# Plain fp32 operands in the local projections and in the gathered attention of a three-stage encoder block

### Which function is being tuned?

```python
def local_attn(x, Wqkv, Wout):            # x is layer-normed; 8 heads of 64, windows of 64
    qkv = x @ Wqkv.T                      # 256 -> 3 * 512
    q, k, v = jnp.split(qkv, 3, axis=-1)
    ...
def heavy_attn(xq, ctx, scores_kv, gamma, Wq, Wkv, Wout, null_kv):   # 128 and 256 gathered rows
    xq = _rms(xq, gamma); ctx = _rms(ctx, gamma)
    q = xq @ Wq.T; k, v = split(ctx @ Wkv.T)          # 8 heads of 64
    v = v * scores_kv
    k = concatenate([null_k, k]); v = concatenate([null_v, v])
    attn = softmax(q @ k.T * SCALE)                   # 128 x 257 for each head
    return (attn @ v) @ Wout.T
out = null_q everywhere; out[selected rows] = heavy * sq; out = out + light
```

### Which lines change?

The local projections and all products of the third stage take plain fp32 operands, one matmul instead of three. The splits (high part by ScalarE, low part by VectorE or GpSimd) go. In the third stage the scores of two heads stand in the two row halves of TensorE; the attention is normalised before its transposes; the values are the stationary operand, so that its output comes out transposed, two heads in the two column halves; the null value enters by one more product with a prepared `nw`; the order of the tiles and the engines that take them are new, and the last normalisation moves from VectorE to ScalarE.

```diff
-    ("ga 0 gather", "S 0 heads", "S 1 heads", "skv 0 gather", "ga 1 gather", "T 0 heads", "S 2 heads"),
-    ("T 1 heads", "S 3 heads", "O 0 heads", "oT 0 final"),
...
+    ("S 0 heads", "S 1 heads", "ga 0 gather", "O 2 final"),
+    ("T 3 final", "nT 0 final", "skv 0 gather", "ga 1 gather"),
+    ("S 2 heads", "S 3 heads", "O 3 final", "q 0 gather"),
+    ("T 0 heads", "k 0 gather", "hv 0 final"),
+    ("S 4 heads", "S 5 heads", "O 0 heads", "sc 0 final"),
+    ("T 1 heads", "sc 1 final", "k 1 gather"),
+    ("S 6 heads", "S 7 heads", "O 1 heads", "v 0 gather"),
+    ("T 2 heads", "v 1 gather"),
...
-            nc.tensor.matmul(out_, a(LO), b(HI), start=start, stop=False)
-            nc.tensor.matmul(out_, a(HI), b(LO), start=False, stop=False)
-            return nc.tensor.matmul(out_, a(HI), b(HI), start=False, stop=stop)
...
 elif kind == "xl":
-    nc.scalar.activation(xl32[:, n, :], b, ACT.Identity, bias=lnb[:, n:n + 1], scale=lnw[:, n:n + 1]).then_inc(c_act, 1)
-    act.wait_ge(*taken(f, name))
-    nc.scalar.activation(xlT[:, HI, n, :], xl32[:, n, :], ACT.Copy).then_inc(s_xhi, 1)
+    ins = nc.scalar.activation(xlT[:, n, :], b, ACT.Identity, bias=lnb[:, n:n + 1], scale=lnw[:, n:n + 1])
...
-    nc.vector.tensor_tensor(xlT[:, LO, n, :], xl32[:, n, :], xlT[:, HI, n, :], ALU.subtract).then_inc(s_xlo, 1)
...
 elif kind == "lp" and n < 2 * M2:
-    pe.wait_ge(s_xlo, 2 * (prevs + 1))
+    pe.wait_ge(*taken(f, "xl 1"))
     for c in range(C):
-        ins = product(b, lambda part: wl[:, part, c, n * P:(n + 1) * P], lambda part: xlT[:, part, c, :], c == 0, c == C - 1)
+        ins = nc.tensor.matmul(b, wl[:, c, n * P:(n + 1) * P], xlT[:, c, :], start=c == 0, stop=c == C - 1)
...
-nc.gpsimd.tensor_copy(nsplit[:, HI, :, :], norm[:, par, :, :]).then_inc(h_nhi, 1)
-nc.gpsimd.tensor_tensor(nsplit[:, LO, :, :], norm[:, par, :, :], nsplit[:, HI, :, :], ALU.subtract).then_inc(h_split, 1)
...
+def divide(j, f, of):
+    g, pair, slots = f - (j == 3), slice(2 * j, 2 * j + 2), 2 * (j % 2)
+    dve.wait_ge(*taken(g, "S", 2 * j + 1))
+    link(nc.vector.reciprocal(rech[:, pair], sumh[:, pair]))
+    for r in range(2):
+        nc.vector.tensor_scalar(ph[:, slots + r, 0:NKV], ph[:, slots + r, 0:NKV], rech[...], None, ALU.mult)
+    nc.vector.tensor_tensor(pn[:, of, pair], ph[:, slots:slots + 2, NKV:NKV + 1], rech[:, pair], ALU.mult)
...
 # TensorE, third stage
-    ins = product(b[:, 0:NKV + 2], lambda part: qh[r:r + D2, par, part, n // 2, :], lambda part: kh[r:r + D2, par, part, n // 2, :], True, True)
+    for r in range(2):
+        nc.tensor.matmul(into[r][:, 0:NKV + 1], qh[D2 * r:D2 * r + D2, par, n // 2, :], kh[D2 * r:D2 * r + D2, par, n // 2, :], start=True, stop=True)
...
-    for s in range(2):
-        ins = nc.tensor.matmul(b[:, 0:W2H], pTh[:, n % 4, s * P:(s + 1) * P], vh[:, par, s, n, :], ...)
+    for s in range(2):
+        for r in range(2):
+            h = 2 * n + r
+            ins = nc.tensor.matmul(b[D2 * r:D2 * r + D2, 0:NQ], vh[:, of, s, D2 * h:D2 * (h + 1)],
+                                   pTh[:, n % 2, (2 * r + s) * P:(2 * r + s + 1) * P], ...)
...
-    for part in (LO, HI):
-        for t in range(T):
-            ins = nc.tensor.matmul(b[:, 0:NSEL], nsplit[:, part, t, n * P:(n + 1) * P], oh[:, t, :], ...)
+    for t in range(T):
+        ins = nc.tensor.matmul(b[:, 0:NSEL], norm[:, 1 - par, t, n * P:(n + 1) * P], oh[:, t, :], ...)
...
 # k, v, hv: product(...) -> one matmul on xa, whk, whv, who; sc: two matmuls -> one; oT: gone
+    nc.tensor.matmul(b[:, 0:E], pnT[:, :], nw[:, :], start=True, stop=False)
+    for j in range(M2):
+        ins = nc.tensor.matmul(b[:, 0:E], oaT[:, j, :], who[:, j, :], start=False, stop=j == M2 - 1)
```

More of the change, by code:

```diff
@@ L30 @@
 M2 = IN2 // P
-W2H = D2 + 1
 MASKED = -1.0e9
@@ L288, in block_kernel @@
             rs = sb1("rs", [P, 2, T])
-            wl = sb1("wl", [P, 2, C, 3 * IN2], F32R); wlo = sb1("wlo", [P, M2, E])
+            wl = sb1("wl", [P, C, 3 * IN2]); wlo = sb1("wlo", [P, M2, E])
             qkl = sb1("qkl", [P, 2 * M2, S])
-            xlT = sb1("xlT", [P, 2, C, S], F32R)
+            xlT = sb1("xlT", [P, C, S])
             parts = sb1("parts", [P, 2, S], F32R)
@@ L758, in _ @@
                                                              suml[:, 2 * n:2 * n + 2, :].rearrange("p h j -> p (h j)")).then_inc(s_lrec, 1)
[L759 to L764, removed]
                                     if "prev" in has and (m, k) == (2, 0):
@@ L857, in tile @@
                                     for c in range(C):
-                                        ins = product(b, lambda part: xlT[:, part, c, t * P:(t + 1) * P],
-                                                      lambda part: wl[:, part, c, 2 * IN2:], c == 0, c == C - 1)
+                                        ins = nc.tensor.matmul(b, xlT[:, c, t * P:(t + 1) * P], wl[:, c, 2 * IN2:], start=c == 0, stop=c == C - 1)
                                 elif kind == "S":
@@ L976, in sem3 @@
                 return step_sems2[-1]
[L977 to L981, removed]
+            whq, whk, whv = (sb3(n, [P, C, IN2]) for n in ("whq", "whk", "whv")); who = sb3("who", [P, M2, E])
@@ L1031, in _ @@
                     def _(act):
[L1033 to L1038, removed]
+                        act.wait_ge(h_nw, 1)
+                        nc.scalar.activation(nw[:, :], PS[:, 2, 0:E], ACT.Copy)
                         act.wait_ge(r_key, 1)
@@ L1098, in _ @@
                                        allow_small_or_imprecise_dtypes=True).then_inc(h_init, 1)
-                        nc.gpsimd.memset(vh[:, :, :, :, D2:W2H], 1.0).then_inc(h_init, 1)
-                        nc.gpsimd.memset(nv_b[:, :, D2:W2H], 1.0).then_inc(h_init, 1)
-                        nc.gpsimd.memset(null_col[:, :, 1:2], 0.0).then_inc(h_zero, 1)
-                        pool.wait_ge(h_zero, 1)
+                        nc.gpsimd.memset(nv_blk[:, :, :], 0.0).then_inc(h_zero, 1)
+                        nc.gpsimd.memset(pn[:, :, :], 0.0).then_inc(h_zero, 1)
+                        pool.wait_ge(h_zero, 2)
                         pool.wait_ge(h_w, 16 * 7)
-                        for n, (src, dst) in enumerate(zip(w_in, (whk, whv, who))):
-                            pool.wait_ge(h_whi, n + 1)
-                            nc.gpsimd.tensor_tensor(dst[:, LO, :, :], src[:, :, :], dst[:, HI, :, :], ALU.subtract)
+                        for m in range(M2):
+                            for a in range(2):
+                                nc.gpsimd.tensor_copy(nv_blk[D2 * a:D2 * (a + 1), m, 2 * m + a:2 * m + a + 1],
+                                                      nv_col[D2 * a:D2 * (a + 1), m:m + 1]).then_inc(h_blk, 1)
+                        pool.wait_ge(h_blk, H2)
                         for par in range(2):
-                            pool.wait_ge(h_whi, 4 + par)
-                            nc.gpsimd.tensor_tensor(kh[:, par, LO, :, NKV:NKV + 2], null_col[:, :, :],
-                                                    kh[:, par, HI, :, NKV:NKV + 2], ALU.subtract)
+                            nc.gpsimd.tensor_copy(kh[:, par, :, NKV:NKV + 1], null_col[:, :, :]).then_inc(h_init, 1)
                     @block.tensor
                     def _(pe):
+                        pe.wait_ge(h_w, 16 * 7)
+                        pe.wait_ge(h_blk, H2)
+                        for m in range(M2):
+                            ins = nc.tensor.matmul(PS[:, 2, 0:E], nv_blk[:, m, :], who[:, m, :], start=m == 0, stop=m == M2 - 1)
+                        ins.then_inc(h_nw, 1)
                         pe.wait_ge(r_slot, 2)
@@ L1162, in _ @@
                             if "onehot" in has:
-                                if before(f - 1, "onehot") and f > 1:
-                                    sp.wait_ge(h_split, before(f - 1, "onehot"))
+                                if had(f, "gather"):
+                                    sp.wait_ge(h_full, full(f - 1, "ga", 1))
                                 sp.dma_start(norm[:, par, :, :].rearrange("p t e -> p (t e)"),
@@ L1252, in _ @@
                                     if kind == "T":
-                                        ins = nc.scalar.activation(pTh[:, n % 4, :], b[:, 0:NKV], ACT.Copy)
+                                        ins = nc.scalar.activation(pTh[:, n % 2, :], b, ACT.Copy)
+                                    elif kind == "nT":
+                                        ins = nc.scalar.activation(pnT[:, :], b[:, 0:NQ], ACT.Copy)
+                                    elif kind == "ga":
+                                        ins = nc.scalar.activation(xa[:, n, :], b[:, 0:NSEL], ACT.Copy, scale=gam[:, n:n + 1])
+                                    elif kind == "k":
+                                        ins = nc.scalar.activation(kh[:, 1 - par, 2 * n:2 * n + 2, 0:NKV],
+                                                                   b.rearrange("p (m s) -> p m s", s=NKV), ACT.Copy)
```

(103 more changed lines are left out.)

168 lines of the change are left out of this document (52 added, 116 removed), and 6 rows, old and new, of the table HEAVY_TILES.

### Where does the old version spend its time?

How to read it: one execution, slowest core, us unless ns; L and a number is a source line. 1 busy time by engine, 2 the same in 40 slices (tenths; PEclk the granted TensorE clock), 3 DMA queues, 4 the chain that set the end, 5 groups by cost and what they waited for, 6 DMA issues and landing times. The chain is left out here.

```text
span 4880.6 us, 76833 instructions
## 1 busy us (share of the span) xinstructions
PE 4339.8 (89%) x27192; PEld 2672.7 (55%) x27192; DVE 3103.3 (64%) x6175; ACT 2532.9 (52%) x5407; POOL 1289.9 (26%) x1367
## 2 busy tenths in 40 slices
PE   3799999999999999999999999999998529999998
PEld 1355555555555555555555555555554318888887
DVE  3566666666666666666666666666663466766665
ACT  0355555555555555555555555555566524444443
POOL 1022222222222222222222222222222114344433
PEclk8899999999999999999999999999999759999998
DMA  3222222121222212122211222211110011222221
GB/s 108 75 64 70 72 62 66 62 62 62 69 67 66 65 62 62 62 65 74 62 62 62 68 70 68 66 62 62 59 39 14 15 38 64 65 73 76 73 65 61
DMA packets 192662, 307.38 MB, mean 63 GB/s; under 512 B 40416, under 2 KB 80288, under 8 KB 192288
## 3 DMA queue, kind: packets, MB, share of 16 engines
q1 hardware_dynamic: 192288, 302.48, 19.8%
HBM read 182.52 MB, written 117.70 MB: 62 GB/s over the span
## 5 line engine op out<-in xcount | busy, mean ns | idle before, releaser
L695 DVE TENSOR_REDUCE nmax<-PS 128x2 f32<-128x1024 f32 x1024 | 1252.3, 1223 | 705.8 <-PE PS L950 705.4
L584 ACT ACTIVATE probs<-PS 128x1024 f32<-128x1024 f32 x1024 | 1048.0, 1023 | 565.8 <-PE PS L937 562.3
L531 POOL TENSOR_TENSOR pl_own<-pl_own,recl 128x768 f32<-128x768 f32 x192 | 281.5, 1466 | 1183.2 <-DVE recl L757 1183.2
L937 PE MATMUL PS<-qs,ks 50*128 50x512 f32 x2048 | 517.5, 502 | 28.8 <-ACT probs L584 25.8
L804 PE MATMUL PS<-probs,vx 128*17 128x512 f32 x4096 | 540.8, 600 | 0.0
L950 PE MATMUL PS<-ks,qs 48*128 48x512 f32 x2048 | 441.7, 426 | 65.2 <-DVE nmax L695 47.0
L563 ACT ACTIVATE pl_own<-PS,nml 128x256 f32<-128x256 f32 (+1 forms) x768 | 337.1, 450 | 111.0 <-DVE nml L706 64.5
L937 PEld LDWEIGHTS PS<-qs,ks 50*128 50x128 f32 x2048 | 192.4, 185 | 362.8 <-issue 255.5
L912 PE MATMUL PS<-qk,vl 128*64 128x256 f32 (+3 forms) x2560 | 229.0, 325 | 95.7 <-ACT qk L624 95.4
L912 PEld LDWEIGHTS PS<-qk,vl 128*64 128x64 f32 x2560 | 190.5, 139 | 216.8 <-ACT qk L624 192.3
L205 PE MATMUL PS<-xlT,wl 128*128 128x512 f32 x512 | 224.7, 439 | 68.1 <-DVE xlT L763 68.1
(11 more groups left out here) (232 smaller groups left out, 8977.0 us busy)
## 6 DMA issues: line engine op xcount, KB each, us to landing
parts_d<-parts SPq DMA_DIRECT2D x256, 256.0 KB, 2.0
qs<-parts_d SPq DMA_DIRECT2D x768, 64.0 KB, 2.2
ks<-parts_d SPq DMA_DIRECT2D x768, 64.0 KB, 2.2
xT_s<-in_xT_dram SPq DMA_DIRECT2D x32, 512.0 KB, 3.7
xn<-in_x_dram SPq DMA_DIRECT2D x32, 512.0 KB, 3.8
norm_d<-xn SPq DMA_DIRECT2D x32, 512.0 KB, 2.6
light_d<-x SPq DMA_DIRECT2D x32, 512.0 KB, 3.2
norm<-norm_d SPq DMA_DIRECT2D x32, 512.0 KB, 4.9
```

The costliest lines, as they stand in the source:

```text
L531: nc.gpsimd.tensor_tensor(wide, wide, recl[:, h, 0:3].rearrange("p (j a) -> p j a", a=1) .broadcast_to([P, 3, 2 * P]), ALU.mult).then_inc( ...
L584: nc.scalar.activation(probs[:, 2 * (n % 3):2 * (n % 3) + 2, :], PS[:, 2:4, :], ACT.Exp).then_inc(s_p, 1)
L695: nc.vector.reduce_max(top[:, u // 2 % 4, u % 2, :], PS[:, 0:2, :], AX.X, negate=True).then_inc(s_max, 1)
L937: ins = nc.tensor.matmul(PS[:, 2 + a, :], ks[par][rows, slot, t * P:(t + 1) * P], qs[par][rows, slot, :], start=True, stop=True)
```

### How fast was the old version?

| | before |
|---|---|
| time, median of 3 runs | 4892.42 us (4885.9 to 4897.87) |
| the profiled execution | 4882.3 us, span 4880.6 us |
| mean granted TensorE clock | 0.965 |
| PE busy | 4339.8 us (89%) |
| PEld busy | 2672.7 us (55%) |
| DVE busy | 3103.3 us (64%) |
| ACT busy | 2532.9 us (52%) |
| POOL busy | 1289.9 us (26%) |
| PE busy from 80 to 3550 us (first stage) | 3212.5 of 3470 us |
| PE busy from 3900 to 4860 us (third stage, with the end of the middle one) | 825.4 of 960 us |

### Did it help?

Change in run time: +3.3%.

The changed kernel takes 5051.37 us (median, 5049.37 to 5055.3) against 4889.16 us for the kernel before beside it: a ratio of 1.033 with a 95% interval of 1.0312 to 1.0348. It is slower by 162 us, where 88 were forecast, and lies above the range.

What follows compares the result with a forecast made beforehand. TensorE was taken to bound both changed stages, so the sum was of its time: 4892 + 47 (projections) + 40 (third stage), about 4979 us. It predicted 4980 us, range 4915 to 5045 us, with chance 0.85 of slower by over 0.3%.

Steps and rivals of the forecast that it cites:

- The projections cost +115 us and give back a wait of 68 us, net +47: First stage: twelve plain fp32 tiles a sequence cost 0.3 us more each; the 68.1 us wait for xlT's low part goes.
- the way to the other side: Both stages: freed ScalarE and VectorE remove 100 us or more of TensorE gaps, near 4870 us; faster by over 0.3%: 0.09.
- gathers +2.4 us a phase, k and v +1.3: Third stage, per sequence: two gathering tiles go from 1.57 to 2.8 us each, +2.4; four k and v tiles add 1.3.
- Scores -2.4 us a phase through the row halves: Third stage, per sequence: overlapping row halves cut scores from about 0.55 us a head to about 0.24, -2.4 us.
- Output, scatter and slot scores +1.7 us a phase: Third stage, per sequence: output projection, scatter and slot scores in plain fp32 together add about 1.7 us.
- Values and lost transposes -1.7 us, short waits unchanged: Third stage, per sequence: stationary values and lost transposes give back about 1.7 us, an estimate; short ScalarE waits may shrink or return.
- Sum +1.3 us a phase: Third stage: net of all its terms per sequence of about 26 us, +1.3 us, about +40 us over the stage.
- the two failed terms: Third stage, per sequence: scores -2.4 us through row halves, and output projection, scatter and slot scores about +1.7 us.

### Why the direction was right and the size was not

The main cause of the loss is what was forecast: one plain fp32 matmul holds TensorE longer than the fp32r matmuls on split operands that it replaces (three of them, or two where one operand is exact). A tile of 128x512 with two chunks took 1.59 us as six fp32r matmuls and takes 1.91 us as two fp32 ones; a gathering tile of 384 columns took 1.57 us as eight fp32r matmuls and takes 2.78 us as four fp32 ones. TensorE bounds both stages, so this is paid in time: with the projections alone in plain fp32 the kernel took 4931.0 us against 4884.3, and with the gathers and slot scores alone 5007.9 us. By its parts, in the traces: some 46 us are the projections, 99 us the gathers and slot scores at full clock (third stage 965.1 us against 865.8 with these alone plain and the slot scores at 128 columns), 34 us a granted clock that falls in the third stage, and -6 us all the rest; the sum of 173 us stands against 167 measured, and the start of the kernel alone differs by 10 us between the two traces.

For the cost of a product the Trainium skill, page "FP8 and Floating Point Precision", section "TensorE Precision Notes", says that true fp32 takes four passes through the array. The trace agrees: 512 fp32 columns cost 1.81 us / 2 = 0.91 us inside a run of tiles, four times the 0.23 us at which fp32r matmuls of 512 columns start. In the projections three passes became four; in the gathers, where the one-hot operand had needed no split, two became four.

Step by step:

- **The projections cost +115 us and give back a wait of 68 us, net +47.** The direction and the wait were right: 68.1 us for the low part of the operand before, 1.0 us after. That the net came out, +47 us by the medians with the projections alone in plain fp32, is luck in part. The rows give 1.92 - 1.59 = 0.33 us a tile, which is 127 us; rounding it to 0.3 left 12 us out. And a gain was missed: in the kernel before, the granted clock fell to half for 3.4 us behind 10 of 26 such waits (from 300 to 3600 us), and such a sequence took 116.9 us instead of 115.4. With plain projections it never fell in that stretch. That is some 15 us, and 127 - 67 - 15 = 45. That the wait brought the clock down is read from the rows: no run took the wait away and kept the split products.
- **The freed ScalarE and VectorE could remove further gaps of TensorE (named as the way to the other side).** They did not: the waits for qk and nmax were 95.4 and 47.0 us before and are 95.6 and 48.1 us with the whole change.
- **Third stage, gathers +2.4 us a phase, k and v +1.3.** Right: +2.5 (5.54 us against 3.04) and +1.2. (At the rate of the 1.92 us tile a gathering tile would take 2.88 us and not the 2.8 that I wrote; it takes 2.78.)
- **Scores -2.4 us a phase through the row halves.** This term failed. It gave -1.4. Two of the eight heads overlapped in row halves before already, since their tiles stood side by side in the order (the "x2" in the score rows behind the first gathering tile meant just that: two heads in 0.56 us, 4320.55 to 4321.11 us), so the old cost was 7 x 0.56 = 3.9 us and not 8 x 0.55. And a pair of halves costs 0.63 us by itself where I had put 0.48, taken from inside a longer run of such matmuls.
- **Output, scatter and slot scores +1.7 us a phase.** Too low: the output projection went from 1.52 to 2.25 us, the scatter from 1.15 to 2.0 and the slot scores from 0.92 to 1.71 us, +2.4 together.
- **Values and lost transposes -1.7 us, short waits unchanged.** About right: -1.9, and the waits went from 1.2 to 1.4 us a phase.
- **Sum +1.3 us a phase.** A clean phase is +2.95 us (28.83 against 25.88), so the two failed terms, 1.0 and 0.7 us a phase, are worth some 50 us over the stage.
- **The clock was not in the sum at all.** In about twenty phases the granted clock fell to 1.2 GHz for one gathering tile, which then took 4.52 us instead of 2.83. That is 20 x 1.69 = 34 us, and making the matmuls ahead of it 128 columns wide, with the order of the tiles kept, took just that from the third stage (993.0 to 958.9 us) at a granted clock of 1.00.

The failed terms, 50 us, and the clock, 34 us, make 84 us, against 87 by which the third stage missed its forecast (127 against 40). All the rest of the change in the third stage (row halves, stationary values, new order, and plain fp32 in k, v, output and scatter) is nearly neutral as a whole: with all slot scores 128 columns wide, the third stage took 958.9 us with the whole change and 965.1 us with the gathers alone changed.

Where the 0.7 us gap comes from is seen but was not tested: VectorE's two divisions, in the timeline of the changed kernel, last 0.62 us elsewhere and 2.96 us while GpSimd builds `base`.

```profile
4503.07 0.62 DVE L1223 TENSOR_SCALAR ph<-ph,rech 128x256 f32<-128x256 f32 x2
...
4518.84 3.63 POOL L1159 TENSOR_SCALAR base<-nq_b,unch 128x256 f32<-128x256 f32 x4 [0.86 <-issue]
4522.09 2.96 DVE L1223 TENSOR_SCALAR ph<-ph,rech 128x256 f32<-128x256 f32 x2
4522.55 2.35 POOL L1161 TENSOR_TENSOR base<-base,light 128x1024 f32<-128x1024 f32 x1
```

The Trainium skill, page "SBUF — State Buffer", section "SBUF: two separate sides", describes a port pair that GpSimd shares with those VectorE instructions that run in a two-port mode or read two inputs from SBUF; whichever of the two starts first holds it alone for its whole length. The rows agree with it, as the divisions end at 4525.05 us and GpSimd's last instruction at 4524.90 us; no run here moved the GpSimd work away.

### What carries over to other kernels?

Price an fp32 product by passes before replacing a split: three fp32r matmuls cost three passes, two where one operand is exact, and plain fp32 costs four, so where TensorE is the bound the split wins by 0.3 us a tile of 128x512 and the plain form wins only what the wait for the splitting costs. Here that was 2.27 us a sequence, and 1.4 us of lower clock behind it in ten sequences, against 4.0 us. So look at the clock of the dense work behind a wait too, and not at the wait alone. Price small pieces from rows where they stand alone, not from inside long runs, and read counts such as "x2" before multiplying. And look for long stretches of matmuls with one or a few columns next to dense work: PE shows busy in them, but the granted clock may fall after them, while widening them to 128 columns cost 0.07 us here.

### What did the runs show that was not expected?

Sixteen one-column fp32 records with 128x128 weights take 1.71 us, and sixteen with 128 columns 1.78 us. In the changed kernel the clock fell after the first in two phases of three, and with the second in none. With the same one-column records it fell in fifteen phases behind dense work without a near gap, in none of the steady phases when a gathering tile and a value tile stood right ahead and five transposes behind, and in about twenty with a gap of 0.7 us ahead. TensorE was reported busy through all of these records, and over 150 us for the same time (142.97 and 142.91 us) at a granted clock of 0.94 and of 1.00. In the changed kernel even phases with the same instructions ran with and without a fall; what decides it stays open.

The kernel before lost clock too, in its first stage, behind 10 of 26 waits of about 2.27 us in the middle of dense work. The change took these falls away and made new ones in the third stage.
